# Fourteen projections moved into the first pass's ring, and GpSimd's large memsets taken out, in a two-layer attention kernel

### What does this kernel compute?

```python
# x: (2, 64, 96, 96) float32, n = 9216 positions in an image
def layer0(x):                       # 32 inner channels
    g, theta, phi = proj(Wg, bg), proj(Wt, bt), proj(Wp, bp)
    att = softmax(einsum('bcn,bcm->bnm', theta, phi), axis=-1)
    y = einsum('bnm,bcm->bcn', att, g)
    return einsum('bcn,oc->bon', y, Wo) + bo + x

def layer1(x):                       # q, k with 8 channels, v with 64
    attn = softmax(einsum('bnd,bdm->bnm', q, k), axis=-2)
    return einsum('bcm,bnm->bcn', v, attn) + x

out = layer1(layer0(x))
```

### What does the change do?

The large memsets at the start go; matmuls read 96 or 98 rows in place of 128. The weights arrive in two transfers, the second behind the input. Six of the twenty projections stay ahead of the pass; fourteen go into its ring, and through `raw` (four buffers, before two) and GpSimd. For that the first forty units go through eight tiles column by column. The rows for the second layer are zeroed by two transfers from the zeroed `warm` tile, before by GpSimd.

```diff
-        jobs = [(name, c) for c in range(CH) for name in ("sum", "diff")]
-        jobs[4:4] = [("theta", 0), ("theta", 1)]
+        FIRST_CHUNKS = 2
+        FIRST_TILES = FIRST_CHUNKS * BANK // 128
+        jobs = [("sum", 0), ("diff", 0), ("theta", 0), ("sum", 1), ("diff", 1), ("theta", 1)]
...
+        psi = [(name, c) for c in range(FIRST_CHUNKS, CH) for name in ("psum", "pdiff")]
+        for k, item in enumerate(psi[1:]):
+            AT_UNIT[max(k, 2 * k - 2)] = item
         for k in range(2, BLOCKS):
-            AT_UNIT[BLOCK_UNITS * (k - 2) + 13] = ("theta", k)
+            AT_UNIT[BLOCK_UNITS * (k - 2) + (13 if k > 2 else 24)] = ("theta", k)
...
-        A_ORDER = [("diff", 0)]
+        A_ORDER = [psi[0], ("diff", 0)]
...
+        def a_unit(g):
+            return (g % FIRST_TILES, g // FIRST_TILES) if g < FIRST_TILES * AU else divmod(g, AU)
+        def psd_items(u):
+            last = -(-(A_AT[u] + 2 * AW[u]) // BANK) - 1
+            return LATE.index(("pdiff", last)) + 1 if last >= FIRST_CHUNKS else 0
...
-            sp.dma_start(w[:, :], wpack).then_inc(w_in, 16)
+            sp.dma_start(w[:, 0:W_FIRST], wpack[:, 0:W_FIRST]).then_inc(w_in, 16)
             for k in range(PARTS):
                 sp.dma_start(x_sb[:, k * PW:(k + 1) * PW], x[:, k * PW:(k + 1) * PW]).then_inc(x_in[k], 16)
+            sp.dma_start(w[:, W_FIRST:W_COLS], wpack[:, W_FIRST:W_COLS]).then_inc(w_rest_in, 16)
...
-            sp.wait_ge(q_zero, 1)
+            sp.wait_ge(s_max, A_UNITS)
+            for r in range(D, P3, D):
+                sp.dma_start(psd[r:r + D, :].bitcast(F32).rearrange("p (a n) -> p a n", n=128),
+                             warm[0:D, :].unsqueeze(1).broadcast_to((D, N // 128, 128))).then_inc(q_zero, 16)
...
-            for _ in range(9):
+            for _ in range(12):
                 nc.tensor.matmul(ps[:, 7, 0:128], warm[:, :], warm[:, :], start=True, stop=True)
...
-            pe.wait_ge(rest_zero, 2)
...
-                    if k < 2:
-
-                        pe.wait_ge(proj_lo, len(jobs) - (0 if k else 4))
+                    if k == 0:
+                        pe.wait_ge(proj_lo, len(jobs) - 1)
+                    elif k < FIRST_TILES * AU and k % FIRST_TILES == 0:
+                        pe.wait_ge(late_lo, psd_items(k // FIRST_TILES))
...
-            for rest in (psd, th, ph):
-                nc.gpsimd.memset(rest[P3:K].bitcast(F32), 0.0).then_inc(rest_zero, 1)
-            pool.wait_ge(rest_zero, 3)
-            nc.gpsimd.memset(ph[P3:P3 + 2, :].bitcast(F32), 1.0).then_inc(ones_rows, 1)
...
+                if n == 2 * (CH - FIRST_CHUNKS) + 2:
+                    nc.gpsimd.memset(ph[P3:P3 + 2, :].bitcast(F32), 1.0).then_inc(ones_rows, 1)
...
-            nc.gpsimd.memset(psd[0:P3].bitcast(F32), 0.0).then_inc(q_zero, 1)
```

More of the change, by code:

```diff
@@ L24 @@
 P3 = 3 * D
-W_T, W_P, W_QK = 0, 2 * P3, 4 * P3
+W_BT, W_BP = 0, 1
+W_T = 2
+W_P = W_T + 2 * P3
+W_FIRST = W_P + 2 * P3
+W_QK = W_FIRST
 W_G = W_QK + 4 * D
@@ L32 @@
 W_BV = W_BG + D
[L33 to L36, removed]
+W_BQK = W_BV + C
+W_BO, W_LOW, W_BLOW = W_BQK + 1, W_BQK + 2, W_BQK + 3
+W_COLS = W_BQK + 4
 def attention_kernel(nc, x, wpack, out):
@@ L56, in attention_kernel @@
     A_LEAD = 3
+    RAW = 4
     assert 2 * sum(AW) == H and max(AW) <= BANK
@@ L145, in attention_kernel @@
                 absd = sb("absd", [128, AU, 2, BANK], F32, pass_a)
-                raw = sb("raw", [P3, 2, BANK], F32, pass_a)
+                raw = sb("raw", [P3, RAW, BANK], F32, pass_a)
             with ExitStack() as pass_b:
@@ L164, in attention_kernel @@
         warm_zero = sem("warm_zero")
-        w_in, x_in = sem("w_in"), [sem(f"x_in{k}") for k in range(PARTS)]
+        w_in, w_rest_in = sem("w_in"), sem("w_rest_in")
+        x_in = [sem(f"x_in{k}") for k in range(PARTS)]
         id_zero, ident_done, ones_done, w_half_done = sem("id_zero"), sem("ident_done"), sem("ones_done"), sem("w_half_done")
-        rest_zero, ones_rows = sem("rest_zero"), sem("ones_rows")
+        ones_rows = sem("ones_rows")
         proj_mm, proj_hi, proj_lo = sem("proj_mm"), sem("proj_hi"), sem("proj_lo")
@@ L182, in attention_kernel @@
         result_out = sem("result_out")
-        jobs = [(name, c) for c in range(CH) for name in ("sum", "diff")]
-        jobs[4:4] = [("theta", 0), ("theta", 1)]
+        FIRST_CHUNKS = 2
+        FIRST_TILES = FIRST_CHUNKS * BANK // 128
+        jobs = [("sum", 0), ("diff", 0), ("theta", 0), ("sum", 1), ("diff", 1), ("theta", 1)]
         def job_bank(k):
-            return (k - len(jobs)) % 8
+            return (2, 3, 6, 0, 1, 4)[k]
         GT = 3
@@ L198, in attention_kernel @@
         AT_UNIT = {}
+        psi = [(name, c) for c in range(FIRST_CHUNKS, CH) for name in ("psum", "pdiff")]
+        for k, item in enumerate(psi[1:]):
+            AT_UNIT[max(k, 2 * k - 2)] = item
         for k in range(2, BLOCKS):
-            AT_UNIT[BLOCK_UNITS * (k - 2) + 13] = ("theta", k)
+            AT_UNIT[BLOCK_UNITS * (k - 2) + (13 if k > 2 else 24)] = ("theta", k)
         for k in range(BLOCKS):
-            AT_UNIT[BLOCK_UNITS * k + 3] = ("phi", k)
+            AT_UNIT[BLOCK_UNITS * k + 3 if k > 1 else 27 + 3 * k] = ("phi", k)
         for k in range(THIRDS - 1):
@@ L219, in attention_kernel @@
         RING = [item for item in A_ORDER if item[0] != "sum"]
-        LATE = [item for item in RING if item[0] in ("theta", "phi")]
+        LATE = [item for item in RING if item[0] in ("theta", "phi", "psum", "pdiff")]
+        def a_unit(g):
[3 more added lines that the diff above has]
+            return LATE.index(("pdiff", last)) + 1 if last >= FIRST_CHUNKS else 0
         stacks = {"theta": (th, W_T, 1, W_BT), "phi": (ph, W_P, 2, W_BP)}
@@ L234, in split_target @@
         def split_target(name, c):
-            if name in ("sum", "diff"):
-                at = int(name == "diff") * H + c * BANK
-                return psd[0:P3, at:at + BANK], 2, W_BP if name == "sum" else None
+            if name in ("sum", "diff", "psum", "pdiff"):
+                at = int(name in ("diff", "pdiff")) * H + c * BANK
+                return psd[0:P3, at:at + BANK], 2, W_BP if name in ("sum", "psum") else None
             dst, _, lo, bias = stacks[name]
@@ L316, in _ @@
             for k, (name, c) in enumerate(jobs):
-                if k >= 8:
-                    pe.wait_ge(proj_lo, k - 7)
                 if name == "sum":
@@ L322, in _ @@
                 nc.tensor.matmul(ps[0:P3, job_bank(k), :], lhs, block_of_x(c), start=True, stop=True).then_inc(proj_mm, 1)
-            pe.wait_ge(rest_zero, 2)
             def half_unit(k, g, banks):
-                t, u = divmod(g, AU)
+                t, u = a_unit(g)
                 for c in range(2):
                     col = A_AT[u] + c * AW[u]
-                    mm = nc.tensor.matmul(banks[:, c, 0:AW[u]], th[:, t * 128:(t + 1) * 128],
-                                          psd[:, k * H + col:k * H + col + AW[u]], start=True, stop=True)
+                    mm = nc.tensor.matmul(banks[:, c, 0:AW[u]], th[0:P3, t * 128:(t + 1) * 128],
+                                          psd[0:P3, k * H + col:k * H + col + AW[u]], start=True, stop=True)
                 return mm
@@ L336, in _ @@
                 if name == "sum":
+                    if k == 1:
+                        pe.wait_ge(proj_lo, len(jobs))
                     if k >= 2:
@@ L357, in _ @@
                 elif name == "g":
+                    pe.wait_ge(w_rest_in, 16)
                     for t in range(GT):
@@ L362, in _ @@
                 else:
-                    mm = nc.tensor.matmul(banks[0:P3, 0, :], stack_weights(name, k), block_of_x(k),
-                                          start=True, stop=True)
+                    if d == 0:
+                        pe.wait_ge(proj_lo, 2)
+                    if name == "psum":
+                        pe.wait_ge(x_in[k], 16)
+                    lhs = w_half[:, int(name == "pdiff"), :] if name in ("psum", "pdiff") else stack_weights(name, k)
+                    mm = nc.tensor.matmul(banks[0:P3, 0, :], lhs, block_of_x(k), start=True, stop=True)
                 mm.then_inc(d_mm, 1)
@@ L381, in scores0 @@
                     at = (third * 2 + h) * UW + c * BANK
-                    mm = nc.tensor.matmul(unit(g)[:, c, :], ph[:, t * 128:(t + 1) * 128], th[:, at:at + BANK],
+                    mm = nc.tensor.matmul(unit(g)[:, c, :], ph[0:P3 + 2, t * 128:(t + 1) * 128],
+                                          th[0:P3 + 2, at:at + BANK],
                                           start=True, stop=True)
@@ L478, in scores1 @@
                     pe.wait_ge(q_in[j // 3], 16 * (3 if j == 0 else 2))
+                if t == 0 and j == 0:
+                    pe.wait_ge(q_zero, 32)
                 for c in range(2):
                     at = CHUNKS[j][c] * BANK
-                    mm = nc.tensor.matmul(buffer(r)[:, c, :], th[:, t * 128:(t + 1) * 128], psd[:, at:at + BANK],
```

(38 more changed lines are left out.)

### Where does the old version spend its time?

The page is one execution under the profiler, slowest core; times in us unless marked ns, Lnnn a source line. Parts: engine busy times, 40 slices in busy tenths (PEclk is TensorE's granted clock), DMA queues, the critical chain, the costliest instruction groups (busy, mean ns, idle before and its releaser), DMA issues.

```text
span 1964.6 us, 27510 instructions; the slowest of 8 cores (1962.2 to 1964.6 us)
## 1 busy us (share of the span) xinstructions
PE 1781.1 (91%) x10236; PEld 892.3 (45%) x10236; DVE 1888.2 (96%) x2181; ACT 1741.3 (89%) x2261; POOL 228.9 (12%) x369
## 2 busy tenths in 40 slices
PE   7999999989999999999999997888888888888887
PEld 3666666654444444444444453333333333333333
DVE  7999999999999999999999989999999999999998
ACT  5888888978888888888888869999999999999998
POOL 6111111130000000000000012111111111111111
PEclk8999999999999999999999999999999999999999
DMA  2000000000000000000000020000000000000000
GB/s 59 1 1 1 1 1 1 1 1 2 1 1 1 1 1 1 2 1 1 1 1 1 1 49 1 1 1 1 1 1 1 1 1 0 1 1 1 0 1 13
DMA packets 2655, 7.69 MB, mean 4 GB/s; under 512 B 424, under 2 KB 696, under 8 KB 2456
## 3 DMA queue, kind: packets, MB, share of 16 engines
q1 hardware_dynamic: 2520, 5.93, 1.2%
HBM read 2.90 MB, written 0.59 MB: 2 GB/s over the span
## 4 chain that ended last, share of the span: by engine, by line
DVE 30%; PE 13%; ACT 5%; issue 4%; DVEq 0%; ACTq 0%
DVE stat L754 28%; PE ps L382 5%; PE ps L391 5%; ACT ps L664 4%; ACT p_third L664 1%; PE ps L481 1%; DVE stat L786 1%; DVE stat L792 1%; DVE stat L828 1%; DVE z_sb L723 1%; PE ps L526 0%; PE ps L396 0%; ACT p L611 0%; PE ps L466 0%; PE ps L423 0%
## 5 line engine op out<-in xcount | busy, mean ns | idle before, releaser
L754 DVE TENSOR_REDUCE stat<-ps 128x1 f32<-128x1024 f32 x648 | 747.1, 1215 | 11.1 <-PE ps L481 10.9
L611 ACT ACTIVATE p<-ps 128x1536 f32<-128x1536 f32 x432 | 604.6, 1451 | 96.5 <-PE ps L382 90.5
L742 DVE TENSOR_TENSOR psum_p<-p,psum_p 128x1536 f32<-128x1536 f32 (+1 forms) x426 | 661.7, 1617 | 21.0 <-ACT p L611 19.1
L481 PE MATMUL ps<-psd,th 128*128 128x512 f32 x1296 | 470.7, 447 | 140.9 <-ACT ps L664 64.0
L664 ACT ACTIVATE ps<-ps,stat 128x1024 f32<-128x1024 f32 x432 | 470.2, 1088 | 17.3 <-DVE stat L754 17.2
L711 DVE CUSTOM_DVE_ANT_1 absd<-ps,absd 128x920 f32<-128x920 f32 (+1 forms) x360 | 381.7, 1115 | 11.9 <-PE ps L331 10.5
L382 PE MATMUL ps<-th,ph 128*128 128x512 f32 x1296 | 375.2, 422 | 4.5 <-ACT p L611 3.0
L331 PE MATMUL ps<-psd,th 128*128 128x460 f32 (+1 forms) x1440 | 377.1, 400 | 1.5 <-DVE part L711 0.7
L481 PEld LDWEIGHTS ps<-psd,th 128*128 128x128 f32 x1296 | 195.0, 188 | 397.8 <-ACT ps L664 229.6
L569 ACT ACTIVATE absd<-ps 128x920 f32<-128x920 f32 (+1 forms) x360 | 322.7, 940 | 26.3 <-PE ps L331 11.5
L391 PE MATMUL ps<-p,gT 128*32 128x384 f32 x3456 | 335.3, 494 | 2.8 <-ACT z_sb L596 2.0
(11 more groups left out here) (86 smaller groups left out, 647.7 us busy)
## 6 DMA issues: line engine op xcount, KB each, us to landing
x_sb<-x SPq DMA_DIRECT2D x9, 256.0 KB, 7.1
psd<-qk SPq DMA_DIRECT2D x6, 192.0 KB, 2.9
th<-qk SPq DMA_DIRECT2D x1, 576.0 KB, 6.7
w<-wpack SPq DMA_DIRECT2D x1, 531.0 KB, 3.8
out<-x_sb SPq DMA_DIRECT2D x2, 256.0 KB, 2.1
th<-qk SPq DMA_DIRECT2D x1, 384.0 KB, 4.6
th<-qk SPq DMA_DIRECT2D x1, 192.0 KB, 3.5
th<-nmT SPq DMA_DIRECT2D x6, 12.0 KB
```

What stands on the lines that cost most here:

```text
L481: mm = nc.tensor.matmul(buffer(r)[:, c, :], th[:, t * 128:(t + 1) * 128], psd[:, at:at + BANK], start=True, stop=True)
L611: nc.scalar.activation(p0[:, g % P_SLOTS, :], unit(g).rearrange("p a n -> p (a n)"), ACT.Exp)\
L742: nc.vector.tensor_tensor(total, mine, total, ALU.add).then_inc(p_summed, 1)
L754: nc.vector.tensor_reduce(stat[:, t % 2, NM + j:NM + j + 1], buffer(r).rearrange("p a n -> p (a n)"), AX.X, ALU.max, negate=True).then_inc ...
```

### What were the times without the change?

| what | value |
|---|---|
| time, median of 3 | 1970.91 us (1968.26 to 2088.91) |
| profiled execution | 1966.43 us, span 1964.6 us |
| VectorE busy | 1888.2 us, 96% of the span |
| TensorE busy | 1781.1 us, 91% |
| ScalarE busy | 1741.3 us, 89% |
| GpSimd busy | 228.9 us, 12% |
| first pass: VectorE's unit (L711), 360 of them | 381.7 us, mean 1115 ns; period 1.04 us back to back |
| first pass: ScalarE's absolute value (L569) | 322.7 us, mean 940 ns |
| first pass: GpSimd's split of a ring projection (L855, L858) | 0.61 + 1.29 us |
| input and weights | 2.90 MB, the last of it moved before 13 us |

### Faster or slower?

The kernel now needs 6.3% more time.

The changed kernel takes 2098.49 us (median) against 1969.91 us: ratio 1.0628, interval 1.0588 to 1.0668. Each median counts one execution in a second, slower state (2179.75 and 2088.91 us); the ratio leaves these out and isn't the quotient of the medians. The profiled execution took 2090.96 us, with a span of 2089.1 us on its slowest core. On all eight cores the mean granted clock of TensorE fell from 0.99 or more before to between 0.83 and 0.85 in the profiled execution.

A forecast was written before the change was run, and what follows sets the result against it. It took everything to hang on the chain to the first maximum, since VectorE then runs its units almost back to back. Sum: 1970.9 - 23 + 11 = about 1959 us; predicted 1958 us, range 1949 to 1966.

The forecast's parts named there:

- the second layer as untouched: Second layer: the change was said to act only on head and first forty first-pass units; only zero rows mentioned, at nothing.
- the head: Start of the kernel, up to the first unit's maximum: that maximum moves from 38.58 to about 15.5 us, 23 us earlier.
- 11 us given back: First 24 units of the first pass: fourteen further projections cost 10 us, and short GpSimd stalls 1 us.
- The four small operations on the weights: VectorE's weight scaling at the start: done at about 16.4 us before, when GpSimd's second memset ends; about 5 us after.
- the price of the ring: First 24 units of the first pass: fourteen further projections, one every second unit, at 0.7 us each, 10 us in all.
- 1 us more of stalls: First pass: GpSimd's pair of 0.61 and 1.29 us, 27 us for fourteen projections, just fits; short stalls cost 1 us.
- the prediction's estimate for TensorE, 2.8 us: First pass: TensorE's time for two units with one projection in the ring, about 2.8 us, against ScalarE 2.57 and VectorE 2.08.
- The second layer's zero rows: Zeroing for the second layer: two transfers with all of the second pass to land, costing or gaining nothing.
- The rival that was given: First pass: each ring projection costs TensorE and ScalarE time in series, 22 us for fourteen; kernel 1970 us; no separate chance.

### Why was the prediction wrong?

**What failed: taking the second layer as untouched.** The prediction said that the change acts on the head and on the first forty units of the first pass. It summed 23 us gained there and 11 us given back, and forecast 1958 us. It put at nothing, without a reason, the line of the diff that cuts the second layer's score matmuls from 128 driven rows to 96:

```diff
-                    mm = nc.tensor.matmul(buffer(r)[:, c, :], th[:, t * 128:(t + 1) * 128], psd[:, at:at + BANK],
+                    mm = nc.tensor.matmul(buffer(r)[:, c, :], th[0:P3, t * 128:(t + 1) * 128], psd[0:P3, at:at + BANK],
```

The moving operand is zero in the rows left out, and at the full clock the cut would indeed have been free: a pair of matmuls takes 0.73 us either way. But the clock didn't stay full. In the profiled executions 19.0 us were gained by the start of the second layer and 143.5 us lost in it, together 124.5 us; the medians, 2098.49 and 1969.91 us, differ by 128.6 us.

**The main cause.** In the second layer VectorE sets the pace, and TensorE is busy some 244 of 300 us at the full clock. With 128 rows driven, in 96 of which the moving operand is zero, the granted clock holds at 1.00 (2.4 GHz) but for a short fall at the start of the layer; with 96 it goes to and fro between 1.00 and 0.50 (1.2 GHz), 0.59 and 0.66 in two windows of 300 us. At 0.50 TensorE is the slowest engine, and VectorE waits 130.7 us for the score matmuls, against 10.9 us before. Three runs show it. The changed kernel with the second layer over 128 rows again took 1946.87 us with the clock at 1.00. The kernel before with these rows alone cut to 96 took 2121.83 us with the clock at 0.56 to 0.61. With 96 rows in the first half of the layer and 128 in the second the clock was 0.57 and then, behind the switch, 1.00, and the time 2026.4 us.

**Why the first layer was spared.** Its matmuls were cut to 96 and 98 rows as well, and in its first pass the clock stayed at 1.00 from 40 to 400 us. There TensorE is shown busy 359.84 of 360 us. That it had no pauses to speak of is the likely reason; no run put pauses there to test it. That 96 rows can hold the clock in the second layer too was shown: with a third matmul added to each pair, TensorE of the slowest core was busy 286 of 300 us, its clock was 1.00 there, and the kernel took 1998.53 us, 100 us less than without the added work. Whether the added columns or the filled pauses did it is open.

The Trainium skill, "TensorE: Matmul & The Clock Gate", in "A second HAM failure mode: psum-queue depth-cycling", tells of small pauses between groups of matmuls that make the clock oscillate between half and full. The trace agrees in part: the clock was 1.00 before 1450 us and 0.50 from 1455 to 1470 us, and the pauses ahead of that fall were 0.28 to 0.55 us; but with 128 rows and pauses of 0.26 to 0.60 us the clock stayed at 1.00, so pauses alone didn't bring the fall here. The Trainium skill, on the same page, in "Step-by-step: what each phase is for", says of loading weights that the row count doesn't matter to the timing. This case agrees: in the first pass, at the full clock, a weight load took 188 ns with 128 rows and 188 ns with 96.

**What held: the head.** The four small operations on the weights, said to wait for GpSimd's memsets, went from 11.92 to 0.68 us, and the first maximum moved from 38.58 to 14.26 us, 24.3 us where 23 were forecast.

**What held: the price of the ring.** Fourteen projections in the ring, put at 10 us and 1 us more of stalls, gave back 24.3 - 15.4 = 8.9 us by the end of the first pass. The pattern in the timeline is the one summed: one maximum on time, the next 0.5 to 0.6 us late, waiting for TensorE. Two units took 2.64 us (30.62 to 33.26 us); the prediction's estimate for TensorE, 2.8 us, was near, though it doesn't say from what it was worked out.

**What was missed on the good side.** The second layer's zero rows, moved from a GpSimd memset to transfers, were put at nothing. Between the end of the first pass and the second layer another 3.6 us were gained, the rest of the 19.0, and the trace points to this memset; no run moved it alone. Before, it (7.78 us from 433.57 us) ran beside VectorE's small cast of the row maxima, on which the second pass's first transfer hangs, and the cast took 7.53 us; after, 0.18 us. That transfer was issued 9.2 us after the reduction of the maxima began (442.70 us) before, and 4.8 us after it (422.87 us) in the changed kernel. It looks like the same effect as in the head, where before the change the four operations ended about 0.1 us after a memset did. The Trainium skill, "SBUF — State Buffer", in "Who interferes with whom", says that a VectorE instruction in a two-port mode, which casts and scalar operations can enter, and a GpSimd instruction exclude each other for the whole instruction. The trace agrees: the cast began 0.29 us after the memset and ended within 0.1 us of its end; which mode it was in, no row shows.

**The rival that was given** (projections costing their time in series, 1970 us) did not occur. No way to over 2000 us was on the list. Without the cut of the rows in the second layer the range of 1949 to 1966 us would have been missed too, by little and on the other side: 1946.87 us, since the head gave 1.3 us more than forecast, the ring cost 2.1 us less, and the 3.6 us above were not in the sum.

### What carries over to other kernels?

Before rows or columns are taken out of matmuls because "they cost no time", ask whether TensorE has pauses in that stage: where another engine sets the pace, that work may be what holds the clock, and here 32 rows of a zero operand were worth 143 us. Test such a cut in each stage by itself; here it was harmless in the first pass, where TensorE had hardly a pause. A GpSimd memset next to a small VectorE operation on the critical path is worth taking out or moving to a transfer, at both ends of a pass.

### What was not expected of the hardware?

Rows that add nothing to the result count for the clock (the moving operand is zero in all of the 32, the stationary one in 30 of them): 1.00 with them, 0.56 to 0.66 without, at the same duration of a matmul while the clock is full (0.73 us a pair). Both operands were cut together, so no run shows which operand's rows count. The fall is no lasting state: in the changed kernel the clock rose again after each stretch in which TensorE ran without a pause at 0.50 (5.00 of 5 us busy) and fell again after one at 1.00 with pauses (3.96 of 5 us busy). And at 3.96 of 5 us busy, the kernel before, with 128 rows, did not fall again after its short fall at the start of the layer (244 of 300 us busy at 1.00): the busy time of TensorE alone doesn't tell how near its clock is to falling.
